# Relative attention: buffers reordered so that the seventh key-major exponential, not the first, waits for the bias stores, and the first key-major tile issued behind two query-major ones

## The chip, the cores and the metric

One Trainium2 chip, eight cores. Each core computes half of one of the four batch elements' output rows (cores 2b and 2b+1 share batch element b; the odd one works on the reversed sequence), with no communication between cores. The metric is the device time in microseconds of the slowest of the eight cores; lower is better.

## The reference, cut to what matters

Six residual layers are chained. The change lies in the fifth, an attention with relative positions on both queries and keys, `x: [4, 1024, 256]` read as 4 sequences with 16 heads of 16 features. In the kernel it covers 512 query rows and 1024 keys per core.

```python
q, k, v = (qkv[0] * scale, qkv[1], qkv[2])
attn = q @ k^T                                       # einsum bhid,bhjd->bhij
idx = clip(j - i, -31, 31) + 31                      # 63 buckets
qL = einsum('bhid,hdm->bhim', q, rpe_k_table)
attn = attn + take_along_axis(qL, idx, -1)
kL = einsum('bhjd,hdm->bhjm', k * scale, rpe_q_table)
attn = attn + swapaxes(take_along_axis(kL, idx, -1), 2, 3)
attn = softmax(attn)
out = attn @ v + (attn summed by bucket) @ rpe_v_table
out = out @ w_proj.T + b_proj
```

## The kernel before, in words

The phase that changes is `rel_attend`, the last part of the relative attention. Its work is ordered by hand: each engine has one program, written as a loop over turns `d` (0 to 47), and semaphores tie the programs together.

**The bias tables.** `Bias` computes, for every query and head, the 96 bias values of a band around the diagonal. They are built in the buffer `Gt` (`a1b_G` in the trace, 24,576 bytes in every partition), and SyncE stores them to DRAM (`a_bias`, L2001) in four groups of four heads, each in four DMAs; from there they are read back in the layout of the scores as `Gx` (L2279 and L2284). `Gt` belongs to an outer, already released pool, so the buffers of `rel_attend` lie over it. What is written there must wait for `bias.wait_out(engine, n)`, which is true once the stores of group n have landed.

**Two passes over the scores.** There are 64 tiles per pass: 4 groups of heads, 4 blocks of 128 queries, 4 heads.
- By query (`by_query(t)`, L2562): scores of 128 queries by 1024 keys in the PSUM buffers `S` (and, for the first 18 tiles, each third one in `ST`). VectorE takes the row maximum (`top`, L2508), ScalarE the exponential of a 192-wide band (`band`, L2450, into `Pb`).
- By key (`by_key(q)`, also L2562): the same scores with keys in partitions, in `ST`. The row maxima, turned and stored in two rows of `Q` (`shift_rows`, L2236, from `a1c_mhl`), are subtracted by the matmul itself. ScalarE takes the exponential of all of it (`probabilities`, L2432, from `ST` into one of 8 slots of `PT`); `values` multiplies `PT` with the values into `PV`.

Turn d does query tiles 2d and 2d+1 and key tiles 2(d-10) and 2(d-10)+1; `JLAG` is 10, so key tiles begin in turn 10, and `values` begins in turn 12 (`VLAG`). On TensorE a turn is: `turn_band` (four transposes, L2594, of the bands), `by_key` of the first key tile, two `by_query`, `turn` (in some turns a transpose: `shift` L2727, `diag` L2735, `back` L2742), `by_key` of the second, `values`. In the turns before 10 one or six matmuls (`fill`, L80) that compute nothing of the output stand where `by_key` is missing, and turn 10 has four of them ahead of its first `by_key`. `ST` holds one key tile, so each `by_key` waits for the exponential of the one before it.

**The first exponential.** `PT` lies partly over `Gt`: slot 0 ends 512 bytes ahead of it, slots 1 to 6 and part of 7 lie on it or just behind. `probabilities(0)` waits for all four `bias.wait_out`.

**Queues.** SyncE issues, in this order: loads of group 0 and 1, bias stores 0 and 1 between them, `load_bias(1)`, bias stores 2 and 3, `load_queries(2)`, and then in the loop over groups `diagonals(0)` (L2314, four gathers from `a_band` to `Dt`, which turn 12's `diag` transposes), `load_bias(2)`, `load_keys(2)`, `load_values(1)`, `load_windows(1)`. GpSimd issues the eight small DMAs `constants(2)` (L2215 to L2220) before its loop over the band stores (`store`, L2370); in the loop stand `shift_rows` for group 0, the sums of the lower part (`lower`, L2379 and L2380) and `left_values`, which waits for `load_values`. Query tiles of group 2 begin in turn 16 and wait for `constants(2)`, `load_queries(2)` and `load_keys(2)`.

Of the kernel before, what the change touches and what calls it, by code (L numbers as in the profile page):

```python
# [29 lines left out]
F16 = mybir.dt.float16  # L30
# [3 lines left out]
P = 128  # L34
# [2099 lines left out]
    return None  # L2134


LAST = ND + 16
FREE = 2 * (ND - JLAG)


def rel_attend(nc, G, A, wpT, BDv, rvd, QKD, END, GD, PW, VD, CST, bias):
# [15 lines left out]
    with ExitStack() as ctx:  # L2157
        sb = lambda n, sh, d=F32: ctx.enter_context(nc.sbuf_tensor(f"a1c_{n}", sh, d))
        ps = lambda n, sh: ctx.enter_context(nc.psum_tensor(f"a1c_{n}", sh, F32))
        PbT = sb("PbT", [BW, RING, 512])  # L2160
        PT = sb("PT", [P, 8, 2 * CW])
        lt = sb("lt", [P, 8, 160])
        Q = [sb(f"Q{n}", [P, 4, CW], F16) for n in range(3)]
        KLt = [sb(f"KL{n}", [P, 4, CW], F16) for n in range(3)]
        KRt = [sb(f"KR{n}", [P, 4, CW], F16) for n in range(3)]
        Gx = sb("Gx", [P, 2, 4, 8, BW])
        identp = sb("identp", [P, P])
        nm = sb("nm", [P, 2, 16])
# [3 lines left out]
        VU = sb("VU", [P, 2, TPB, 4, VW])  # L2172
        Vw = sb("Vw", [BW, 2, NQT, 2, 4, VW])
        Dt = sb("Dt", [P, 2, 4, 4, 64])
        DT = sb("DT", [P, 2, 4, P])
        XOT = sb("XOT", [P, CW])
        rs = sb("rs", [P, 4, 4])
        xo = sb("xo", [P, NQT, D])
        bp = sb("bp", [P, D])
        lsum = sb("lsum", [P, NQT, 6])  # L2180
        SP = ps("S", [P, 2, S])
# [15 lines left out]
        def place(q):  # L2197
            use = (q - FREE) % 3
            return ST[:, :, :].rearrange("p g t -> p (g t)") if q < FREE or use == 0 else SP[:, use - 1, :]

        def tiles(half, p, lo, hi):
            at = 0 if half else CW - (P if lo > p else 0)
            return slice(at + P * lo, at + P * hi)
# [36 lines left out]
        def _(sp):  # L2240
# [7 lines left out]
            def load_queries(n):  # L2248
                for g in range(2):
                    r = 64 * g  # L2250
                    for k, part in enumerate((0, 0, 1)):
                        sp.dma_start(Q[n % 3][r + HD * k:r + HD * k + HD, :, :], features(part, n, 0, CW)
                                     ).then_inc(s[f"q_in{n % 3}"], 16)
                    for e in range(2):
                        sp.dma_start(Q[n % 3][r + 50 + 2 * e:r + 52 + 2 * e, :, :],
                                     bass.AP(END.tensor, (NH * e + 4 * n) * S, [[32 * S, 2], [S, 4], [1, CW]])
                                     ).then_inc(s[f"q_in{n % 3}"], 16)
# [72 lines left out]
            load_bias(1)  # L2330
            bias.store(sp, 2)
            bias.store(sp, 3)
            load_queries(2)
            for n in range(NGRP):
                if n >= 1:
                    shift_rows(sp, n)
                diagonals(n)
                if n + 2 < NGRP:
                    load_bias(n + 2)
                if n == 0:  # L2340
                    load_keys(2)
                    load_values(1)
                    load_windows(1)
                if n >= 1 and n + 2 < NGRP:
                    sp.wait_ge(s["ST"], PER * n)
                    load_keys(n + 2)
                    load_queries(n + 2)
                if 1 <= n and n + 1 < NGRP:
                    load_values(n + 1)
                    load_windows(n + 1)  # L2350
# [4 lines left out]
        def _(pool):  # L2355
# [47 lines left out]
            nc.gpsimd.tensor_tensor(G.xo[:, :, :], G.xo[:, :, :], bp[:, :].unsqueeze(1).to_broadcast([P, NQT, D]),  # L2403
                                    ALU.add).then_inc(s["bias"], 1)
            left_values(0)
            constants(pool, 2)
            for g in range(NGRP * NQT):
                store(g)
                if g == NQT - 1:
                    shift_rows(pool, 0)  # L2410
                if g % 2 == 1:
                    lower(g // 2)
                if g % NQT == 2 and g >= NQT:
                    left_values(g // NQT)

        @block.scalar
        def _(act):
# [4 lines left out]
            def probabilities(q):  # L2422
                if not 0 <= q < NSLOT:
                    return
                if q == 0:
                    for n in range(NGRP):
                        bias.wait_out(act, n)
                act.wait_ge(s["ST"], q + 1)
                if q >= 8:
                    H, j = divmod(q - 8, 16)  # L2430
                    act.wait_ge(s["PV"], 8 * H + 2 * (j // 4) + 2)
                nc.scalar.activation(PT[:, q % 8, 0:SPAN], place(q)[:, 0:SPAN], ACT.Exp).then_inc(s["exp"], 1)  # L2432


            def band(t):
# [124 lines left out]
        def _(pe):  # L2560
# [109 lines left out]
            def values(d):  # L2670
# [15 lines left out]
                for V, lo, hi in cuts:  # L2686
                    lo, hi = max(lo, 0), min(hi, NQT)
                    if lo < hi:
                        for c in range(4):
                            ins = mm(PV[32 * c:32 * c + VW, P * lo:P * hi], V[:, n % 2, J, c, :],  # L2690
                                     PT[:, (4 * p + c) % 8, tiles(half, p, lo, hi)], not begun, w == 7)
                        begun = True
                ins.then_inc(s["PV"], 1)
                if w % 2 == 1:
# [59 lines left out]
            fill(LEAD)  # L2754
            for d in range(LAST):
                turn_band(d)
                if d == JLAG:
                    fill(4)
                by_key(2 * (d - JLAG))
                by_query(2 * d)  # L2760
                by_query(2 * d + 1)
                turn(d)
                if d < JLAG:
                    fill(6 if d == 0 else 1)
                by_key(2 * (d - JLAG) + 1)
                values(d)
# [148 lines left out]
```

## Time and profile before

| | |
|---|---|
| median of 3 runs | 469.68 us (468.80 to 470.43) |
| the profiled execution, time | 470.24 us |
| its span, slowest core (7) | 468.5 us |
| spans of the other cores | 460.3 to 467.7 us |
| busy: TensorE, VectorE, ScalarE, GpSimd | 81%, 70%, 49%, 37% |
| `rel_attend` in the span of core 7 | about 303 to 456 us |

The profile is of one execution of the program on all eight cores. Times in the rows count from the first instruction of the core concerned. Matmuls are pipelined, so a busy TensorE need not be at its peak. "PEclk" is the granted TensorE clock as a share of full speed: 1.00 is 2.4 GHz, 0.50 is 1.2 GHz.

### The profile page before, as it was taken

The page shows a single profiled execution, that of the slowest core. Times are in us where ns is not written, and L with a number is a line of the kernel's source. Part 1 is how long each engine was busy: PE and PEld are TensorE (multiplying, and loading weights), DVE is VectorE, ACT ScalarE, POOL GpSimd, SP SyncE. Part 2 cuts the span into 40 slices and gives each one's busy share as a digit, 9 for nine tenths or more (in the row PEclk, how much of TensorE's full clock was granted, in tenths as well). Part 3 has the DMA queues.
Part 4 walks back from the last instruction along what each step waited for, and adds up shares of the span by engine and source line. Part 5 has one row for each costly group of instructions (what it writes and reads, how often), then busy time and mean ns, then how long its engine had stood idle before and what let it go on. Part 6 is the DMA issues. An engine that isn't in the chain of part 4 may idle for free. (4 is left out here: it accounts for less than half of the span.)

```text
span 468.5 us, 13362 instructions; the slowest of 8 cores (460.3 to 468.5 us)
## 1 busy us (share of the span) xinstructions
PE 379.8 (81%) x5491; PEld 238.2 (51%) x5491; DVE 330.2 (70%) x555; ACT 231.8 (49%) x369; POOL 173.1 (37%) x254
## 2 busy tenths in 40 slices
PE   1699398778999959844489999987799999999953
PEld 1365265434367726523267799744445454453442
DVE  2799785588556767987948668798568887871055
ACT  3687453202555257644222263344356776767732
POOL 3045184000000009921193298876454346434000
PEclk9999889979999979995769999998669999999995
DMA  7920049940300034000003345698864655313001
GB/s 207 258 77 1 1 55 127 133 48 1 91 4 3 1 74 125 1 0 1 1 11 128 120 114 112 145 200 222 202 165 123 150 176 122 114 42 75 1 0 46
DMA packets 52213, 40.78 MB, mean 87 GB/s; under 512 B 30356, under 2 KB 48464, under 8 KB 52088
## 3 DMA queue, kind: packets, MB, share of 16 engines
q1 hardware_dynamic: 50232, 33.19, 32.7%
q0 software_dynamic: 1920, 6.74, 4.2%
q8 instruction: 43, 0.70, 0.7%
q14 instruction: 18, 0.15, 0.1%
HBM read 21.64 MB, written 12.96 MB: 74 GB/s over the span
## 5 line engine op out<-in xcount | busy, mean ns | idle before, releaser
L2508 DVE TENSOR_REDUCE a1c_nm<-a1c_S 128x1 f32<-128x1024 f32 x58 | 68.7, 1219 | 13.4 <-PE a1c_S L2562 13.4
L2432 ACT ACTIVATE a1c_PT<-a1c_ST 128x896 f32<-128x896 f32 x51 | 46.7, 916 | 13.1 <-PE a1c_ST L2562 8.5
L2450 ACT ACTIVATE a1c_Pb<-a1c_S,a1c_nm 128x192 f32<-128x192 f32 (+1 forms) x58 | 24.0, 414 | 27.6 <-DVE a1c_nm L2508 27.6
L1621 POOL TENSOR_SCALAR a1p_edged<-a1p_edged 128x256 f32<-128x256 f32 x1 | 0.8, 847 | 99.4 <-DMA a1p_blk<-in_blk_dram 99.4
L385 DVE TENSOR_TENSOR f_hlo<-f_h,f_hhi 128x512 f16<-128x512 f32 x32 | 30.0, 941 | 7.3 <-ACT f_hhi L249 7.2
L2379 POOL TENSOR_TENSOR a1c_lt<-a1c_lt 128x256 f32<-128x256 f32 (+5 forms) x56 | 31.7, 566 | 4.4
L421 PE MATMUL f_psH<-f_xhi,sw1T 128*128 128x512 f16 x64 | 26.6, 416 | 4.6 <-DVE f_xlo L298 4.6
L243 ACT ACTIVATE f_h<-f_psH,b,a 128x512 f32<-128x512 f32 x32 | 24.8, 774 | 10.8 <-PE f_psH L421 10.5
L440 PE MATMUL f_psY<-sw2T,f_hhi 128*128 128x256 f16 x112 | 26.0, 273 | 4.3 <-DVE f_hlo L385 4.2
L421 PE MATMUL f_psH<-f_xlo,sw1T 128*128 128x512 f16 x64 | 26.6, 415 | 0.0
L855 ACT ACTIVATE a_PT<-a_R 128x1024 f32<-128x1024 f32 x20 | 19.4, 1022 | 13.7 <-PE a_R L1220 11.8
L440 PE MATMUL f_psY<-sw2T,f_hlo 128*128 128x256 f16 x112 | 26.0, 273 | 0.0
L2498 DVE COPY a1c_PbT<-a1c_T 96x512 f32<-96x512 f32 x24 | 16.5, 686 | 13.3 <-PE a1c_T L2594 13.3
L2594 PE MATMUL a1c_T<-ident,a1c_Pb 128*96 128x128 f32 x128 | 22.5, 303 | 3.7 <-ACT a1c_PbT L2456 3.3
L2047 PE MATMUL a1b_sums<-a_TK,a_KL 128*32 128x64 f16 x368 | 24.8, 199 | 0.8 <-issue 0.8
L2047 PEld LDWEIGHTS a1b_sums<-a_TK,a_KL 128*32 128x32 f16 x368 | 24.6, 161 | 0.9 <-issue 0.9
L2562 PE MATMUL a1c_S<-a1c_KR,a1c_Q 54*32 54x512 f16 (+14 forms) x434 | 24.9, 352 | 0.0
L2047 PE MATMUL a1b_sums<-a_TK,a_KH 128*32 128x128 f16 x368 | 24.9, 257 | 0.0
L2047 PEld LDWEIGHTS a1b_sums<-a_TK,a_KH 128*32 128x32 f16 x368 | 24.6, 140 | 0.0
L2562 PE MATMUL a1c_PV<-a1c_PT,a1c_VU 128*17 128x512 f32 (+3 forms) x224 | 24.2, 506 | 0.2 <-ACT a1c_PT L2432 0.2
L2370 POOL DMA_DIRECT2D a_band<-a1c_Pb x16 | 8.9, 558 | 40.0 <-ACT a1c_Pb L2450 39.7
L2562 PE MATMUL a1c_ST<-a1c_Q,a1c_KR 60*128 60x128 f16 (+3 forms) x89 | 21.2, 356 | 1.2 <-ACT a1c_PT L2432 0.5
(393 smaller groups left out, 1058.6 us busy)
## 6 DMA issues: line engine op xcount, KB each, us to landing
a_band<-a1c_Pb POOLq DMA_DIRECT2D x16, 384.0 KB, 3.5
a_bias<-a1b_G SPq DMA_DIRECT2D x16, 192.0 KB, 3.7
a1c_Dt<-a_band SPq DMA_DIRECT2D x16, 126.0 KB, 2.8
a1c_Q<-a_qk SPq DMA_DIRECT2D x24, 64.0 KB
a1c_KL<-a_qk SPq DMA_DIRECT2D x24, 64.0 KB
a1c_KR<-a_qk SPq DMA_DIRECT2D x24, 64.0 KB
a1c_Gx<-a_bias SPq DMA_DIRECT2D x16, 96.0 KB, 2.9
a1c_Gx<-a_bias SPq DMA_DIRECT2D x16, 80.0 KB, 3.6
```

The lines of the kernel that those rows point to most:

```text
L243: nc.scalar.activation(h[:, n % NB, :], psH[:, n % NB, :], ACT.Gelu, bias=G.b1[:, m:m + 1], scale=G.a1[:, m:m + 1]).then_inc(s["h"], 1)
L385: nc.vector.tensor_tensor(hlo[:, n % NB, :], h[:, n % NB, :], hhi[:, n % NB, :], ALU.subtract).then_inc(s["hlo"], 1)
L421: last = nc.tensor.matmul(psH[:, n % NB, :], G.sw1T[:, k, m * P:m * P + P], x[:, i % 2, k, :], start=(k + part == 0), stop=(k == KD - 1 an ...
L440: last = nc.tensor.matmul(psY[:, i % 2, t, :], x[:, n % NB, t * P:t * P + P], G.sw2T[:, m, :], start=(m + part + t % 2 == 0), stop=(m == M ...
L855: nc.scalar.activation(PT[:, n % 2, 2 * a:2 * a + 2, :], R[:, 2 * a:2 * a + 2, :], ACT.Exp, scale=0.25).then_inc(s["sexp"], 1)
L2047: return self.nc.tensor.matmul(out, w, x, start=start, stop=stop, skip_group_check=True)
L2379: add = lambda o, x, y: nc.gpsimd.tensor_tensor(o, x, y, ALU.add)
L2432: nc.scalar.activation(PT[:, q % 8, 0:SPAN], place(q)[:, 0:SPAN], ACT.Exp).then_inc(s["exp"], 1)
L2450: nc.scalar.activation(Pb[:, band_slot(t), w0:GW], own_scores(t)[:, I * P - 32 + w0:I * P - 32 + GW], ACT.Exp, bias=nm[:, n % 2, col:col + ...
L2508: nc.vector.tensor_reduce(nm[:, n % 2, col:col + 1], own_scores(t), AX.X, ALU.max, negate=True).then_inc(s["max"], 1)
L2562: return nc.tensor.matmul(out, w, x, start=start, stop=stop, skip_group_check=True)
L2594: ins = nc.tensor.transpose(T[0:BW, at:at + P], Pb[:, band_slot(t), BW * ch:BW * ch + BW], G.ident[:, :])
```

## The change

Four edits, all in `rel_attend`.

1. `DT`, `XOT`, the third buffers of `Q`, `KL` and `KR`, and `xo` are allocated ahead of `PT`, so they now lie where `PT` lay, and only the first two slots of `PT` overlap `Gt`. `PT`'s slots are numbered two on (`PLACE = 2`), so that key tiles 0 to 5 use slots 2 to 7 and key tile 6 is the first in an overlapping slot. The wait for the bias stores moves from `probabilities(0)` to `probabilities(6)`.
2. Since `Q[2]`, `KL[2]` and `KR[2]` now lie over `Gt`, what is written to them waits for all bias stores: on SyncE `load_queries(2)` moves behind `diagonals(0)` and `load_bias(2)`, with a wait; on GpSimd `constants(2)` moves behind the first four band stores, `shift_rows` and `lower(1)`, with a wait.
3. In turn 10 TensorE issues `by_key(0)` behind the two `by_query` instead of ahead of them.
4. The four filling matmuls of turn 10 are gone.

```diff
+PLACE = 2
+OVER_BIAS = 8 - PLACE
...
         PbT = sb("PbT", [BW, RING, 512])
+        DT = sb("DT", [P, 2, 4, P])
+        XOT = sb("XOT", [P, CW])
+        third = [sb(f"{n}2", [P, 4, CW], F16) for n in ("Q", "KL", "KR")]
+        xo = sb("xo", [P, NQT, D])
         PT = sb("PT", [P, 8, 2 * CW])
         lt = sb("lt", [P, 8, 160])
-        Q = [sb(f"Q{n}", [P, 4, CW], F16) for n in range(3)]
-        KLt = [sb(f"KL{n}", [P, 4, CW], F16) for n in range(3)]
-        KRt = [sb(f"KR{n}", [P, 4, CW], F16) for n in range(3)]
+        Q, KLt, KRt = [[sb(f"{n}{k}", [P, 4, CW], F16) for k in range(2)] + [last] for n, last in zip(("Q", "KL", "KR"), third)]
...
             bias.store(sp, 2)
             bias.store(sp, 3)
-            load_queries(2)
             for n in range(NGRP):
...
                 if n == 0:
+                    for m in range(2, NGRP):
+                        bias.wait_out(sp, m)
+                    load_queries(2)
                     load_keys(2)
...
             left_values(0)
-            constants(pool, 2)
             for g in range(NGRP * NQT):
...
                 if g % 2 == 1:
                     lower(g // 2)
+                if g == NQT - 1:
+                    for n in range(NGRP):
+                        bias.wait_out(pool, n)
+                    constants(pool, 2)
...
-                if q == 0:
+                if q == OVER_BIAS:
                     for n in range(NGRP):
                         bias.wait_out(act, n)
...
-                nc.scalar.activation(PT[:, q % 8, 0:SPAN], place(q)[:, 0:SPAN], ACT.Exp).then_inc(s["exp"], 1)
+                nc.scalar.activation(PT[:, (q + PLACE) % 8, 0:SPAN], place(q)[:, 0:SPAN], ACT.Exp).then_inc(s["exp"], 1)
...
-                                     PT[:, (4 * p + c) % 8, tiles(half, p, lo, hi)], not begun, w == 7)
+                                     PT[:, (4 * p + c + PLACE) % 8, tiles(half, p, lo, hi)], not begun, w == 7)
...
                 turn_band(d)
-                if d == JLAG:
-                    fill(4)
-                by_key(2 * (d - JLAG))
+                if d != JLAG:
+                    by_key(2 * (d - JLAG))
                 by_query(2 * d)
                 by_query(2 * d + 1)
+                if d == JLAG:
+                    by_key(0)
                 turn(d)
```

**TensorE, turn 10, before.** `L80` is the filling matmul, `a1c_ST<-a1c_Q` a matmul of a key tile, `a1c_S<-a1c_KR` and `a1c_S<-a1c_KL` those of a query tile; the second and third query matmuls of each tile are like the first.

```order
L2594 MATMUL a1c_T<-ident,a1c_Pb 96x128 x3
L80 MATMUL a1c_PV<-ternary 128x512 x4
L2562 MATMUL a1c_ST<-a1c_Q,a1c_KL 128x384 [waits a0_Fe,a0_norm]
L2562 MATMUL a1c_ST<-a1c_Q,a1c_KR 128x512
L2562 MATMUL a1c_S<-a1c_KR,a1c_Q 32x320 [waits a0_norm]
```

**TensorE, turn 10, now**, from the last transpose of the bands to the second key tile.

```order
L2600 MATMUL a1c_T<-ident,a1c_Pb 96x128 x3
L2568 MATMUL a1c_S<-a1c_KR,a1c_Q 32x320 [waits a0_norm]
```

and, behind the second query tile,

```order
L2568 MATMUL a1c_S<-a1c_Gx,a1c_identp 32x96 x4
L2568 MATMUL a1c_ST<-a1c_Q,a1c_KL 128x384 [waits a0_Fe,a0_norm]
L2568 MATMUL a1c_ST<-a1c_Q,a1c_KR 128x512
L2568 MATMUL a1c_ST<-a1c_Q,a1c_KL 128x384 [waits a0_o2]
L2568 MATMUL a1c_ST<-a1c_Q,a1c_KR 128x512
```

The first two key tiles now stand next to each other, the second still behind the first exponential (its wait, printed `a0_o2`), and both query tiles stand ahead of the first wait for the shift rows (printed `a0_Fe`).

**SyncE, behind the last bias store, before.** The queries of group 2 stand ahead of the gathers of the diagonals.

```order
L2001 DMA a_bias<-a1b_G 16x4x768 x3
L2252 DMA a1c_Q<-a_qk 16x4x512 x3
L2255 DMA a1c_Q<-a_ends 2x4x512 x2
L2252 DMA a1c_Q<-a_qk 16x4x512 x3
L2255 DMA a1c_Q<-a_ends 2x4x512 x2
L2314 DMA a1c_Dt<-a_band 128x4x63 [waits a0t_w_in]
```

**SyncE, the same place, now.**

```order
L2001 DMA a_bias<-a1b_G 16x4x768 x3
L2315 DMA a1c_Dt<-a_band 128x4x63 [waits a0t_w_in]
L2315 DMA a1c_Dt<-a_band 128x4x63 x3
L2280 DMA a1c_Gx<-a_bias 32x8x96 [waits a0_back,a0_pooled]
```

The gathers and the ten loads of `Gx` move up by the ten DMAs of `load_queries(2)`, which stands behind them now, ahead of `load_keys(2)`.

## Rows read from the trace of the kernel before

**Rows 1.** Spans and mean granted clock of the two slowest cores.

```profile
core 5: 467.7 us, clock 0.904
core 7: 468.5 us, clock 0.915
```

**Rows 2.** ScalarE, core 7, in order: start us, busy us, instruction, [idle before <-releaser].

```profile
329.29 0.39 ACT L2450 ACTIVATE a1c_Pb<-a1c_S,a1c_nm 128x160 f32<-128x160 f32 x1 [0.74 <-DVE a1c_nm L2508]
333.80 0.92 ACT L2432 ACTIVATE a1c_PT<-a1c_ST 128x896 f32<-128x896 f32 x1 [4.12 <-DMA a_bias<-a1b_G]
...
335.41 0.92 ACT L2432 ACTIVATE a1c_PT<-a1c_ST 128x896 f32<-128x896 f32 x1 [0.39 <-PE a1c_ST L2562]
```

**Rows 3.** TensorE, core 7: the filling matmuls and the first two key tiles.

```profile
328.77 1.91 PE L80 MATMUL a1c_PV<-ternary 128*128 128x512 f16 x4
331.15 0.32 PE L2562 MATMUL a1c_ST<-a1c_Q,a1c_KL 60*128 60x384 f16 x1 [0.46 <-DMA a1c_Q<-a1c_mhl]
...
334.77 0.50 PE L2562 MATMUL a1c_ST<-a1c_Q,a1c_KL 60*128 60x384 f16 x1 [2.35 <-ACT a1c_PT L2432]
```

**Rows 4.** TensorE, core 7, turn 11: first matmul of each query tile, and the next turn's first transposes.

```profile
336.93 0.44 PE L2562 MATMUL a1c_S<-a1c_KR,a1c_Q 54*32 54x320 f16 x2
...
337.65 0.47 PE L2562 MATMUL a1c_S<-a1c_KR,a1c_Q 54*32 54x320 f16 x2
...
339.08 1.09 PE L2594 MATMUL a1c_T<-ident,a1c_Pb 128*96 128x128 f32 x4
```

**Rows 5.** Core 5: first key tile on TensorE, first exponential on ScalarE.

```profile
330.35 0.47 PE L2562 MATMUL a1c_ST<-a1c_Q,a1c_KL 60*128 60x384 f16 x1 [2.67 <-DMA a1c_Q<-a1c_mhl]
```

```profile
333.42 0.92 ACT L2432 ACTIVATE a1c_PT<-a1c_ST 128x896 f32<-128x896 f32 x1 [5.53 <-DMA a_bias<-a1b_G]
```

**Rows 6.** SyncE's queue, core 7: start us, us over all of a row.

```profile
330.93 1.88 SPq L2252 DMA_DIRECT2D a1c_Q<-a_qk  x3
...
335.73 2.02 SPq L2314 DMA_DIRECT2D a1c_Dt<-a_band  x4
337.84 5.02 SPq L2279 DMA_DIRECT2D a1c_Gx<-a_bias  x8
...
351.14 0.36 SPq L2266 DMA_DIRECT2D a1c_KR<-a_ends  x1
```

**Rows 7.** TensorE, cores 1 and 7: turn 12's transposes of the gathered diagonals.

```profile
340.26 1.08 PE L2735 MATMUL a1c_T<-ident,a1c_Dt 128*128 128x128 f32 x4 [0.45 <-DMA a1c_Dt<-a_band]
```

```profile
342.63 1.11 PE L2735 MATMUL a1c_T<-ident,a1c_Dt 128*128 128x128 f32 x4
```

**Rows 8.** GpSimd, core 7: one of the eight constants' DMAs, fifth and sixth band stores.

```profile
306.35 0.58 POOL L2215 DMA_DIRECT2D a1c_Q<-a_consts  x1
...
333.17 0.56 POOL L2370 DMA_DIRECT2D a_band<-a1c_Pb  x1
341.05 0.54 POOL L2370 DMA_DIRECT2D a_band<-a1c_Pb  x1 [7.32 <-ACT a1c_Pb L2450]
```

**Rows 9.** Core 7: first matmuls of group 2's first query tile (turn 16).

```profile
358.86 0.41 PE L2562 MATMUL a1c_S<-a1c_KR,a1c_Q 54*32 54x448 f16 x8
```

**Rows 10.** DMA issues of 300 to 356 us: count, KB each, median us to landing.

```profile
a1c_VU<-a_values SPq DMA_DIRECT2D x1, 272.0 KB, 4.3
```

**Rows 11.** TensorE, core 7: first product with the values (turn 12); transposes that begin turns 13, 20, 21.

```profile
344.21 1.48 PE L2562 MATMUL a1c_PV<-a1c_PT,a1c_VL 128*17 128x384 f32 x8
345.62 1.09 PE L2594 MATMUL a1c_T<-ident,a1c_Pb 128*96 128x128 f32 x4
...
372.67 0.64 PE L2594 MATMUL a1c_T<-ident,a1c_Pb 128*96 128x128 f32 x4
...
376.13 0.64 PE L2594 MATMUL a1c_T<-ident,a1c_Pb 128*96 128x128 f32 x4
```

**Rows 12.** Core 7 by stretches: us, PE busy (x), PEclk, DMA share, GB/s.

```profile
344.00:348.00 4.00, 4.00 (x45) 0.50 0.60 154
348.00:352.00 4.00, 4.00 (x101) 1.00 0.38 100
```

More of the change, by code:

```diff
@@ L2174, in rel_attend @@
         Dt = sb("Dt", [P, 2, 4, 4, 64])
-        DT = sb("DT", [P, 2, 4, P])
-        XOT = sb("XOT", [P, CW])
         rs = sb("rs", [P, 4, 4])
-        xo = sb("xo", [P, NQT, D])
         bp = sb("bp", [P, D])
```

## The prediction

> **What bounds the kernel now.** I read the spans of the cores first: core 7 is the slowest, core 5 is 0.8 us behind it [rows 1]. The page's chain of waits names only the last phase of the program, which the change doesn't touch, so I looked in the changed phase for the wait that ends last, engine by engine around 330 us, where the first exponential by key falls. On ScalarE that exponential starts at 333.80, after 4.12 us of idling that a bias store ends [rows 2]. On TensorE its input was there much earlier: the first key tile was issued at 331.15, as soon as the shift rows had landed, and behind it TensorE stood still 2.35 us, released by that same exponential [rows 3]. So three things meet in turn 10: the shift rows (landed at 331.15), the bias stores (landed at 333.80), and the loop "key tile, exponential, key tile" through the single buffer `ST`. The reader should see that the last of them, the stores, sets the pace, and that the next one is only some 2.6 us ahead of it.
>
> Behind it TensorE has hardly a gap: it is busy throughout both stretches about 348 us, at half its full clock (1.2 GHz) ahead of 348 and at full clock (2.4 GHz) after it [rows 12]. So a start that is earlier stays earlier unless something with a fixed time (a DMA, the clock) comes in between. The profiled execution took 470.24 us, 0.56 more than the median of the runs, 469.68; my sums are made against the 470.24 and moved to the median at the end.
>
> **The first exponential without the stores.** It then starts when the first key tile is done. From a key tile's start to its exponential's takes 335.41 - 334.77 = 0.64 us at the half clock [rows 2, 3]. The shift rows come from GpSimd's queue, behind instructions that don't move, so I keep their landing: 331.15 + 0.64 = 331.79 in place of 333.80, a gain of **2.0 us** on core 7. On core 5: 330.35 + 0.64 = 330.99 in place of 333.42, a gain of 2.4 [rows 5]. Everything behind it is the old loop: next key tile 0.97 us after the exponential's start, its exponential 0.64 after that, both ways.
>
> **The two query tiles ahead of the key tile.** They must fit in ahead of 331.15 or they hold back what they were to fill. The first follows the bands' transposes, where the fillings stood, at 328.77 [rows 3]. The second waits for band tile 19, done at 329.29 + 0.39 = 329.68 [rows 2]. One query tile takes 337.65 - 336.93 = 0.72 us at half clock from its start to the next one's, somewhat more to its own end [rows 4]. So the second ends at about 330.6, half a microsecond before the shift rows. Cost nothing; the cover is TensorE's wait for the shift rows. If it were gone (shift rows landing at 330), the cost would be that half microsecond. The benefit is that the maxima and bands of turn 10 are ready before the first exponential, which on core 7 they were anyway: zero there.
>
> **The four filling matmuls.** 1.91 us of TensorE that ended at 330.7, all inside the same wait [rows 3]. As time on the path: nothing. What they may do is to the clock. The first key tile ran at full clock just behind them (0.32 us) and the second, behind the 2.35 us gap, at half (0.50) [rows 3]. Without them I take the first at half clock, which the 0.64 already holds. The second key tile already ran at the half clock with the fillings, so by then their effect had gone. Value taken: zero, bounds below.
>
> The Trainium skill, "TensorE: Matmul & The Clock Gate", Part 1, speaks against taking them out: "the default state is throttled, and activity releases the throttle." By that rule the four are activity, and without them the half clock lasts at least over the stretch in which they had lifted it; by the trace nothing on the path lies in that stretch but one key tile, 0.2 us.
>
> **The clock behind turn 12.** Turn 12 took 345.62 - 339.08 = 6.54 us at half clock, turn 20, with the same kinds of work at full clock, 376.13 - 372.67 = 3.46 [rows 4, 11]. So a microsecond at the half clock does 0.53 of one at the full, and each one more costs 0.47. The clock rose at 348, 3.8 us after the first product with the values at 344.21 [rows 11, 12]. If the rise keeps its absolute time while the work comes 2.0 us earlier, 2.0 x 0.47 = 0.9 us of the gain is lost. If it comes right with the first product (342.2), 3.8 x 0.47 = 1.8 us are won in addition. I take it as moving with the work (0), which lies between, since the slowest core is the slowest in part because its rise is late, and with eight cores there will be such a one again.
>
> **SyncE.** `load_queries(2)` takes from 330.93 to 335.73, 4.8 us [rows 6], and only changes places with the gathers of the diagonals and the loads of `Gx`. The last key DMA of group 2 ends at 351.5 as before [rows 6]. The new wait, for stores that land at 333.80, is reached behind the gathers (2.0 us) and the ten loads of `Gx` (5.0 for eight of them), so not before 338: nothing [rows 6]. The gathers go from 335.73 to 330.93; they read the first four band stores, which stand ahead of the shift rows in GpSimd's queue, so they were out well before those landed at 331.15. That matters: on core 1 the transposes of the diagonals already waited 0.45 us for them, on core 7 they ran at 342.63 with no slack that I can see [rows 7]. With issue ending at 333.0 and 4.3 us to landing, as the values' load took [rows 10], they are there by 337.3, and are wanted at 340.6. Left where they were, they would have eaten most of the gain.
>
> What has a fixed time next is group 2's keys: issued by 351.5, and if they take the 4.3 us of the values' load behind them [rows 10], landed at 355.8; the first query tile that needs them starts at 358.86 [rows 9], 356.9 in the new order. 1.1 us of slack left.
>
> **GpSimd.** `constants(2)`, eight DMAs of 0.58 us = 4.6 us [rows 8], leaves 306 and comes back at 333.17, with a wait to 333.80. Queued behind it are the fifth band store, at 333.17 before and 338.4 now, and the sixth, which waited until 341.05 for its bands after 7.32 us idle [rows 8] and is wanted at 339.0 now: 7.3 - 2.0 - 5.2 = 0.1 us left over. `lower(2)` starts as early as it can. Cost nothing. At the front the first band store comes up to 1.6 us earlier, which nobody waits for.
>
> **Sum.** 2.0 + 0 + 0 + 0 = 2.0 us off core 7: 466.5, with core 5 at 465.3. Time 468.2 by the profiled execution, **467.7 against the median**, -0.42%. About 0.3% (1.4 us) is what a measurement of this kernel can tell from no change.
>
> **The rivals.**
> - *The clock takes it back* (chance 0.15, no measurable change). The rise stays where it was, at 348, or falls one such step later on the slowest core. Price: 0.9 us at the fixed time, so 469.68 - 1.1 = 468.6. For it: the rise came 3.8 us after the first product, so it doesn't follow the work closely. Against it: the products and diagonals, the dense work of these turns, come earlier too.
> - *The next DMA is late* (0.10, no change). If the keys of group 2 take half as long again to land as the values' load did, 6.5 us, they hold turn 16 until 358.0 in place of 356.9: gain cut to 0.9, 468.8. For it: the queue is full up to 351.5 and nothing in it gets earlier. Against it: the DMA engines are less busy there than anywhere in these turns, 0.38 of the time [rows 12].
> - *The half clock lasts longer: slower* (0.07). Without the four fillings and with TensorE's fill of small matmuls in turn 10, the clock would not rise behind turn 12 but later. The gain is gone from 2.0 / 0.47 = 4.3 us more of half clock, and the kernel is slower by over 0.3% from 7.2 us: a rise at 353 in place of 346 in the new order. At 8 us: 469.68 - 2.0 + 3.8 = 471.5. Against it: turns 11 to 13 ran at half clock before, and products alone brought the rise; the fillings were 13 us gone by then. By the rule of the Trainium skill named above the fillings' loss would count for this rival.
> - *The change doesn't do what it says* (0.02). If the shift rows landed with the stores, since both go through the same DMA engines, the first key tile would only move the wait: 469.7. The rows say that they landed 2.65 us apart.
>
> **How the numbers follow.** Forecast 0.66: gain of 1.4 to 3.5 us, in which most of the clock term's bounds (1.1 to 3.8) and the different cores lie (its own range 466.2 to 468.3). The range reaches from there over the first two rivals: 466.2 to 469.3. Above lie the slower case and the worst of the no-change ones (0.13), below it some 0.05. Faster 0.66; within 0.3% the first two rivals and the last, 0.26; slower 0.07 and a little for what I have not seen, 0.08.
>
> **What would show it.** In the new profile: the first exponential starts 0.6 to 0.7 us after the first key tile and is released by TensorE, on all cores; the seventh doesn't wait for a store; no row of the diagonals' transposes waits for a DMA; the first query tile of group 2 shows no DMA ahead of it and lies some 2 us earlier; turn 13 begins near 343.6 on the slowest core. Wrong would be: the first key tile later than 331.5 of the same count (query tiles or shift rows in its way); half clock beyond 349; GpSimd's `lower` sums in front of a transpose; spans of cores 7 and 5 unchanged.

## The result and the profile after

The changed kernel takes **468.58 us** (median of 20 runs, 466.08 to 469.48) where the kernel before took 470.25 (20 runs beside it). The ratio is 0.9962, with a 95% interval of 0.9944 to 0.9981: 0.9 to 2.6 us faster. A second measurement, e1 below, gives 0.9933 (0.9910 to 0.9955). The forecast was 467.7 us against a median of 469.68, a ratio of 0.9958: inside the first interval, and just above the end of the second.

The profiled execution took 469.29 us, against 470.24 before, and its slowest core is again core 7. The view of the cores:

```profile
core 5: 463.5 us, clock 0.920
core 7: 467.6 us, clock 0.910
```

These two lines, beside [rows 1], don't show the gain as it is. TensorE's first matmul of the changed phase (`PV<-ident`, `L2751` before and `L2757` now) starts on core 7 at 302.93 before and at 304.74 in this execution:

```profile
304.74 0.63 PE L2757 MATMUL a1c_PV<-ident 128*128 128x128 f32 x4
```

The 1.81 us between them arose in the stages ahead, which the change doesn't touch; over the cores of these two executions this start lies anywhere from 296.7 to 304.7. So from here on a time with a plus sign is counted from that matmul of the same core. By it [rows 2] puts the first exponential of core 7 at +30.87 and [rows 9] the first query tile of group 2 at +55.93.

ScalarE, core 7, in order of time (start us, busy us, instruction, idle before and its releaser):

```profile
330.03 0.40 ACT L2456 ACTIVATE a1c_Pb<-a1c_S,a1c_nm 128x160 f32<-128x160 f32 x1 [0.74 <-DVE a1c_nm L2514]
333.65 0.92 ACT L2438 ACTIVATE a1c_PT<-a1c_ST 128x896 f32<-128x896 f32 x1 [3.23 <-PE a1c_ST L2568]
...
335.27 0.92 ACT L2438 ACTIVATE a1c_PT<-a1c_ST 128x896 f32<-128x896 f32 x1 [0.39 <-PE a1c_ST L2568]
...
346.64 0.92 ACT L2438 ACTIVATE a1c_PT<-a1c_ST 128x896 f32<-128x896 f32 x1 [0.97 <-PE a1c_ST L2568]
```

The first exponential stands where [rows 2] had it behind a bias store; its releaser is now TensorE, and it starts at +28.91. The idle time ahead of it is still 3.23 us: what shrank is not the wait as such but the part of it behind the first key tile. The last row is the seventh exponential, which has the bias wait now, and no DMA is its releaser.

TensorE, core 7, the rows that answer to [rows 3, 7, 9, 11]:

```profile
330.47 0.31 PE L2568 MATMUL a1c_S<-a1c_KR,a1c_Q 54*32 54x320 f16 x2 [0.56 <-ACT a1c_Pb L2456]
...
333.01 0.47 PE L2568 MATMUL a1c_ST<-a1c_Q,a1c_KL 60*128 60x384 f16 x1 [1.97 <-DMA a1c_Q<-a1c_mhl]
...
334.63 0.50 PE L2568 MATMUL a1c_ST<-a1c_Q,a1c_KL 60*128 60x384 f16 x1 [1.01 <-ACT a1c_PT L2438]
...
342.49 1.11 PE L2741 MATMUL a1c_T<-ident,a1c_Dt 128*128 128x128 f32 x4
...
344.08 1.48 PE L2568 MATMUL a1c_PV<-a1c_PT,a1c_VL 128*17 128x384 f32 x8
345.49 0.70 PE L2600 MATMUL a1c_T<-ident,a1c_Pb 128*96 128x128 f32 x4
...
358.01 0.41 PE L2568 MATMUL a1c_S<-a1c_KR,a1c_Q 54*32 54x448 f16 x8
```

The reader should see four things. The second query tile of turn 10 (330.47) is done well ahead of the shift rows. The first key tile waits for those rows, 1.97 us, and starts at +28.27 (+28.22 before): they landed as they did. The gap between the first two key tiles is 1.01 us instead of 2.35. The diagonals' transposes at 342.49 wait for nothing. The first product comes at +39.34 (+41.28 before), turn 13 at +40.75 (+42.69), the first query tile of group 2 at +53.27 (+55.93). So 1.94 us are won by turn 13 and **2.66** by group 2, 0.7 more than went in.

Where the 0.7 comes from is in the stretches of core 7 (us; PE, PEld, DVE, ACT and POOL busy; PEclk; DMA share; GB/s):

```profile
343.00:345.50 2.50, 2.50 (x15) 0.50 (x13) 1.25 (x2) 1.86 (x4) 2.34 (x3) 0.50 1.00 333
345.50:345.80 0.30, 0.30 (x6) 0.30 (x3) 0.00 (x0) 0.17 (x1) 0.25 (x1) 0.73 0.93 342
```

The clock rises at 345.65, +40.9, and rose at 348.0 before [rows 12], +45.1. On this core the rise came 4.2 us earlier while the work came 1.9 earlier.

SyncE's queue and GpSimd, core 7, for [rows 6, 8]:

```profile
332.10 2.33 SPq L2315 DMA_DIRECT2D a1c_Dt<-a_band  x4
334.53 3.89 SPq L2280 DMA_DIRECT2D a1c_Gx<-a_bias  x8
...
339.49 2.57 SPq L2253 DMA_DIRECT2D a1c_Q<-a_qk  x3
...
352.23 0.60 SPq L2267 DMA_DIRECT2D a1c_KR<-a_ends  x1
```

```profile
335.18 0.58 POOL L2216 DMA_DIRECT2D a1c_Q<-a_consts  x1 [0.49 <-issue]
...
339.64 0.60 POOL L2373 DMA_DIRECT2D a_band<-a1c_Pb  x1
340.90 0.57 POOL L2373 DMA_DIRECT2D a_band<-a1c_Pb  x1 [0.66 <-ACT a1c_Pb L2456]
```

The gathers of the diagonals go out at +27.4 to +29.7 (from +32.8 before), and the last key DMA of group 2 is issued by +48.1 (+48.6 before). GpSimd has 0.66 us to spare between the constants and the sixth band store.

In most executions of e5 to e12 some of the cores ran at a lower granted clock, which lengthens any kernel there (in e9, cores 2 and 3 at 0.866 and 0.867 span 471 and 472 us, the others 462 to 465), so the times and ratios of e5 to e12 tell little. What can be compared is the **mean span**: the mean over the four cores of a die (0 to 3 or 4 to 7), in the executions in which each of the four had a clock above 0.9, less the same of the kernel before on that chip. It is a mean over cores, not the slowest core. Its 95% interval is worked out with a die in an execution as one value; in e7, e8 and e9 there are only three such values.

### The profile page after: what moved, and what is told of

Read it like the earlier page. It is cut to its first block and busy times, and to the rows that moved or that the text cites. A ratio compares the mean times of both kernels' runs of the same rounds, so it can differ in the third digit from the quotient of the medians.

```text
span 467.6 us, 13357 instructions; the slowest of 8 cores (460.6 to 467.6 us)
## 1 busy us (share of the span) xinstructions
PE 380.2 (81%) x5487; PEld 238.5 (51%) x5487; DVE 329.4 (70%) x555; ACT 231.9 (50%) x369; POOL 173.4 (37%) x254
## 5 line engine op out<-in xcount | busy, mean ns | idle before, releaser
L2568 PE MATMUL a1c_S<-a1c_KR,a1c_Q 54*32 54x512 f16 (+13 forms) x434 | 24.3, 340 | 1.0 <-ACT a1c_Pb L2456 1.0
L2600 PE MATMUL a1c_T<-ident,a1c_Pb 128*96 128x128 f32 x128 | 21.2, 290 | 3.8 <-ACT a1c_PbT L2462 3.2
L2024 POOL TENSOR_TENSOR a1b_G<-a1b_G,a1b_low 64x512 f32<-64x512 f32 (+1 forms) x16 | 20.6, 1287 | 3.9 <-DVE a1b_G L2039 2.6
```

The costliest lines, as they stand in the source:

```text
L2024: self.nc.gpsimd.tensor_tensor(self.place_of(u), self.place_of(u), self.low_of(u), ALU.add).then_inc(self.s["low_added"], 1)
L2568: return nc.tensor.matmul(out, w, x, start=start, stop=stop, skip_group_check=True)
L2600: ins = nc.tensor.transpose(T[0:BW, at:at + P], Pb[:, band_slot(t), BW * ch:BW * ch + BW], G.ident[:, :])
```

## The experiments

The theory is that of the prediction: what counts is when the first exponential can start; the two query tiles and the fillings add nothing, and the gathers must go first or they take the gain. One rival says that the order of the tiles carries part of the gain, another that the clock does. The first four kernels run on one chip, against 27 runs of the kernel before (469.3 us).

**e1, the changed kernel again.**

> The changed kernel, unchanged, as the base for the others of this chip. Both theories: ratio to the kernel before 0.996 (0.994 to 0.998), first exponential 0.64 us behind the first key tile.

465.93 us, ratio 0.9933 (0.9910 to 0.9955), a little below the 0.994 that was the least expected. Mean span -2.1 us (±0.5). The mean over the cores falls by what the sum says; the median time falls by 3.4 us here and by 1.7 in the first measurement, whose intervals overlap.

**e2, key tile first:** the changed kernel, but in turn 10 the first key tile is issued ahead of the query tiles, as before.

```diff
-                if d != JLAG:
-                    by_key(2 * (d - JLAG))
+                by_key(2 * (d - JLAG))
                 by_query(2 * d)
                 by_query(2 * d + 1)
-                if d == JLAG:
-                    by_key(0)
```

> The changed kernel with the first key tile back ahead of the two query tiles of turn 10. Theory A (the gain is the wait for the bias stores that is gone): the key tile starts when the shift rows land, at the same time; the two query tiles then follow it, their maxima (1.2 us each) come later than the first exponential, so the bands of turn 10 and the second exponential are late by some 0.4 to 1.0 us: slower than the changed kernel by 0.5 to 1 us, 0.1 to 0.2%. Theory B (the gain is the order of TensorE's work, query tiles in the gap): slower by all of the gain, 1.7 to 2 us, back at the kernel before.

467.65 us, ratio 0.9970 (0.9951 to 0.9989): slower than e1, with a mean span 0.8 us longer (±0.5), as theory A of the expectation had it. ScalarE, core 4:

```profile
330.18 0.92 ACT L2438 ACTIVATE a1c_PT<-a1c_ST 128x896 f32<-128x896 f32 x1 [2.98 <-PE a1c_ST L2568]
332.34 0.42 ACT L2456 ACTIVATE a1c_Pb<-a1c_S,a1c_nm 128x192 f32<-128x192 f32 x1 [1.25 <-DVE a1c_nm L2514]
332.66 0.91 ACT L2438 ACTIVATE a1c_PT<-a1c_ST 128x896 f32<-128x896 f32 x1
```

and TensorE there:

```profile
329.55 0.44 PE L2568 MATMUL a1c_ST<-a1c_Q,a1c_KL 60*128 60x384 f16 x1 [3.43 <-DMA a1c_Q<-a1c_mhl]
...
330.07 0.45 PE L2568 MATMUL a1c_S<-a1c_KR,a1c_Q 54*32 54x320 f16 x2
...
331.68 0.50 PE L2568 MATMUL a1c_ST<-a1c_Q,a1c_KL 60*128 60x384 f16 x1
```

TensorE stands idle 3.43 us for the shift rows, and the query tiles then run on the path, between the first two key tiles. VectorE's maximum over the turn's first query tile is late, the exponential of the bands waits 1.25 us for it, and the second exponential by key is queued behind that: it starts 2.48 us after the first, on seven of the eight cores (2.12 on core 6), against 1.61 in the changed kernel. Some 0.5 of these 0.87 us are TensorE's own: with the query tiles in between, the second key tile starts 1.50 us after the first exponential (331.68 - 330.18), in the changed kernel 0.98 (334.63 - 333.65). The rest is the band's. The prediction's zero falls in this point and the rival on the order holds: some 0.9 us of the gain needs the new order.

**e3, queries before diagonals:** the changed kernel with `load_queries(2)` and its wait at their old place in SyncE's queue.

```diff
             bias.store(sp, 3)
+            for m in range(2, NGRP):
+                bias.wait_out(sp, m)
+            load_queries(2)
             for n in range(NGRP):
...
                 if n == 0:
-                    for m in range(2, NGRP):
-                        bias.wait_out(sp, m)
-                    load_queries(2)
                     load_keys(2)
```

> The changed kernel with SyncE's load of group 2's queries (and its wait for the bias stores) back ahead of the gathers of the diagonals. The stores land near 333.8, ten loads take 4.8 us, so the gathers are issued from 338.6 to 340.6 and land about 4.3 us later, at 345; turn 12's transposes want them at 340.6. Theory A with the prediction's claim on the gathers: TensorE waits some 3 to 4.5 us for the gathers in turn 12, slower than the changed kernel by 2 to 4 us and no faster than the kernel before (ratio 1.000 to 1.005). Rival (the gathers had slack all along): ratio as the changed kernel, 0.996.

473.09 us, ratio 1.0084 (1.0055 to 1.0113): slower than the kernel before, and by the mean span 6.1 us (±0.9) slower than e1, where 2 to 4 were expected. SyncE's queue and then TensorE, core 0:

```profile
328.00 1.25 SPq L2253 DMA_DIRECT2D a1c_Q<-a_qk  x3
...
331.84 3.18 SPq L2315 DMA_DIRECT2D a1c_Dt<-a_band  x4
335.11 4.34 SPq L2280 DMA_DIRECT2D a1c_Gx<-a_bias  x8
```

```profile
340.40 1.09 PE L2741 MATMUL a1c_T<-ident,a1c_Dt 128*128 128x128 f32 x4 [4.84 <-DMA a1c_Dt<-a_band]
```

The gathers end their issue at 335.02 and release TensorE at 340.40, 5.4 us later, having stood in front of eight loads of `Gx`. The waits at this row are 3.20 to 5.73 us over the cores. And the clock makes it worse: the rise comes at +44.6 to +52.0, where the changed kernel has it by +41.8.

**e4, fillings back:** the changed kernel with `fill(4)` between the query tiles and the first key tile of turn 10.

```diff
                 if d == JLAG:
+                    fill(4)
                     by_key(0)
```

> The changed kernel with the four filling matmuls back, behind the two query tiles and ahead of the first key tile. They take 0.9 us at full clock or 1.9 at half, in a gap of 1 to 2 us ahead of the key tile. Prediction's term (fillings are worth nothing): same time as the changed kernel, within 0.1%; on a core at half clock the key tile may come up to 0.9 us late. Rival (they keep the clock up): the half clock begins later or is lifted on some cores in turns 10 to 12, the low stretch is shorter than the 13 to 14 us of now, and the kernel is faster by 0.2% or more.

466.47 us, ratio 0.9947 (0.9925 to 0.9969), mean span 0.2 us below e1's (±0.6): no difference that can be told. TensorE, core 4, and its stretches:

```profile
325.91 1.04 PE L80 MATMUL a1c_PV<-ternary 128*128 128x512 f16 x4
327.41 0.32 PE L2568 MATMUL a1c_ST<-a1c_Q,a1c_KL 60*128 60x384 f16 x1 [0.46 <-DMA a1c_Q<-a1c_mhl]
328.81 0.33 PE L2568 MATMUL a1c_ST<-a1c_Q,a1c_KL 60*128 60x384 f16 x1 [1.01 <-ACT a1c_PT L2438]
```

```profile
330.00:330.40 0.40, 0.19 (x2) 0.10 (x2) 0.40 (x1) 0.40 (x2) 0.27 (x1) 1.00 0.90 162
330.40:331.00 0.60, 0.60 (x22) 0.41 (x24) 0.10 (x1) 0.43 (x2) 0.60 (x2) 0.56 1.23 192
```

Both first key tiles run at full clock (0.32 and 0.33 us). The clock falls at +30.8 to +31.8 on all cores, where it did so at +27.6 to +28.2 in e1, and rises where it did, +41.0 to +42.0, on seven of them (+38.3 on core 5). The second exponential follows the first by 1.40 us instead of 1.61. In the profile the first product and the maxima of group 1 come 0.5 us earlier in the mean, which the times can't resolve. So the rival's shorter half clock came (10.2 or 10.3 us on seven cores), and its 0.2% of time didn't show.

The table gives means over the eight cores of the profiled executions, in us from the phase's start; the maxima are the transpose `T<-ident,nm` of group 1, some 13 us behind the rise of the clock, and the rise is read off stretches of 0.2 us, core by core.

| kernel | 1st exponential | 2nd exponential | 1st product | clock rises | maxima |
|---|---|---|---|---|---|
| before | 30.2 | 31.9 | 40.8 | 41.2 to 41.6 (5 cores), 44.2 to 45.0 (3) | 55.6 |
| changed | 28.5 | 30.1 | 38.9 | 40.8 to 41.8 | 54.0 |
| e1, again | 28.6 | 30.2 | 39.0 | 41.2 to 41.8 | 54.2 |
| e2, key tile first | 28.7 | 31.2 | 40.0 | 41.4 to 42.0 (6), 44.4 (2) | 55.1 |
| e3, queries before | 28.5 | 30.0 | 43.6 | 44.6 to 52.0 | 59.5 |
| e4, fillings back | 28.6 | 30.0 | 38.5 | 38.4 (1), 41.0 to 42.0 (7) | 53.7 |

The next four run on another chip (kernel before 478.69 us, mean span 465.2).

**e5, the kernel before without its fillings.**

```diff
-                if d == JLAG:
-                    fill(4)
```

> The kernel before with nothing changed but the four filling matmuls of turn 10 taken out. Prediction's term: worth nothing, ratio 1.000 within 0.15%. Rival (they keep the clock up, as the fillings put back into the changed kernel shortened its low stretch from 13.7 to 10.2 us): on the cores where they stand at full clock nothing changes in time, on those where they lift the clock (three of eight before) the low stretch loses its lifted piece; 0 to 1 us slower.

Ratio 1.0002 (0.9963 to 1.0041); mean span -0.6 us (±1.2). Taking the fillings out costs nothing that shows. The rise lies at +41.3 to +41.7 on three cores and at +44.1 to +45.1 on five; with one profiled execution of each, that it is five and not three says nothing.

**e6, the kernel before, with the bias wait at the second exponential.** No buffer moves: the first exponential writes the slot of `PT` that doesn't overlap `Gt`.

```diff
-                if q == 0:
+                if q == 1:
```

> The kernel before with the wait for the bias stores at the second exponential in place of the first (slot 0 of PT ends ahead of the bias buffer, so no buffer moves). Theory A: the first exponential comes 0.65 us behind the first key tile, 1 to 2 us earlier; the second waits for the band ahead of it, whose maximum comes 2.5 us behind the key tile, and comes 0.5 us earlier than before; then the gathers of the diagonals, issued at the same time as before, hold turn 12 at 40 us behind the phase's start. Gain 0 to 0.5 us, ratio 0.999 to 1.000. Rival (only the first exponential's wait counted, nothing behind it binds): gain as the changed kernel, 0.995.

478.19 us; mean span -1.0 us (±1.8), so that neither no gain nor the whole of it is ruled out by the times. TensorE, core 3:

```profile
340.89 1.09 PE L2735 MATMUL a1c_T<-ident,a1c_Dt 128*128 128x128 f32 x4 [2.01 <-DMA a1c_Dt<-a_band]
```

The first exponential starts at +27.9 to +28.6 on cores 0 to 3, 2 us earlier than before, but the diagonals' transposes wait 1.25 to 2.01 us there for gathers that still stand behind `load_queries(2)`, and the first product is at +40.6 to +41.9, no earlier than before. The clock rises at +44.8 to +48.8 on these four cores. This is the plain test of the sentence "Left where they were, they would have eaten most of the gain": by the first product, they have eaten all of it.

**e7, e6 with the gathers first.**

```diff
             bias.store(sp, 3)
-            load_queries(2)
             for n in range(NGRP):
...
                 if n == 0:
+                    load_queries(2)
                     load_keys(2)
```

> As the one before, and SyncE's gathers of the diagonals and loads of Gx ahead of group 2's queries (no wait needed, as the buffers lie where they lay). Theory A: turn 12 no longer waits for the gathers on any core; gain 0.5 to 0.7 us by the second exponential, more on the cores that waited; ratio 0.998, between e6 and the changed kernel. Rival (the gathers never mattered): same as e6.

475.54 us; mean span -2.4 us (±0.8). No transposes of diagonals wait for a DMA on any core. The first product comes at +40.2 and +39.9 on cores 0 and 1, whose mean clock is above 0.9 (in the changed kernel at 38.9 in the mean, in e2, with the same order of tiles, at 40.0), and at +37.0 to +39.0 on the others. Nothing of `PT` is moved here, and no constants.

**e8, more fillings:** the changed kernel with `fill(6)` ahead of `by_key(0)` and `fill(3)` in each of turns 11 and 12.

```diff
                 if d == JLAG:
+                    fill(6)
                     by_key(0)
                 turn(d)
...
+                elif d == JLAG + 1:
+                    fill(3)
+                elif d == JLAG + 2:
+                    fill(3)
```

> The changed kernel with six filling matmuls ahead of the first key tile and three each in turns 11 and 12, behind their query tiles, which compute nothing of the output. If the clock is what the turns 10 to 12 lose by: low stretch 0 to 7 us in place of 13.7, turn 12 begins values 1 to 2 us earlier, faster than the changed kernel by 0.2 to 0.6%. If fillings only cost time: each is 0.22 us at full clock and 0.43 at half, three in each of two turns on the path, slower by 1.3 to 2.6 us.

475.82 us, ratio 0.9958 (0.9930 to 0.9985); mean span -3.0 us (±1.9). In the profile the half clock lasts 0 to 10.3 us of the phase's first 56, 3.4 or 6.8 on six of the cores, where the changed kernel has it for 13.6 or 13.7 on seven.

The last four run on a third chip (kernel before 477.66 us, mean span 464.1). No ratio is given for them.

**e9, the changed kernel a third time.**

> The changed kernel once more, as the base for the three beside it: ratio 0.993 to 0.996.

475.55 us; mean span -1.5 us (±2.2), so by itself this run tells nothing. Again the clock is at half for 13.6 or 13.7 us on every core, and the first exponential follows the first key tile by 0.43 to 0.65.

**e10, the kernel of e7 again.**

> The kernel before with the wait at the second exponential and the gathers of the diagonals ahead of group 2's queries, on another chip than the first time, where its undisturbed cores came out 2.4 (+-0.6) us below the kernel before, as much as the changed kernel. Theory A (second exponential 1.3 us earlier than in the kernel before, 0.5 later than in the changed one): ratio 0.996 to 0.998. Rival (the gathers' place is the whole of it, and the buffers needn't have moved): 0.993 to 0.995, no different from the changed kernel.

475.42 us; mean span -0.8 us (±1.0). e7 and e10 are the same kernel and differ by 1.6 us, too far apart for one figure: that this kernel is faster than before is likely, and whether it is as fast as the change stays open.

**e11, the kernel of e8 again.**

> Six, three and three fillings in turns 10, 11 and 12, again. In its first profile the part behind the phase's start took 161.4 us on the mean core against 163.2 for the changed kernel, with 0 to 10 us of half clock against 13.7. If that holds: ratio 0.989 to 0.992, faster than the changed kernel by 0.3 to 0.4%. If it was the sample: 0.993 to 0.996.

475.4 us, mean span -2.2 us (±1.3). The profiled execution took 465.33 us. Two stretches of its core 4 and then of the changed kernel's core 4, both with the phase starting 300.4 to 300.9 (columns as above):

```profile
328.00:336.00 8.00, 6.10 (x61) 2.65 (x59) 4.10 (x4) 3.94 (x7) 6.72 (x15) 0.79 0.98 178
336.00:344.00 8.00, 7.34 (x139) 3.73 (x137) 5.84 (x6) 5.90 (x10) 6.77 (x12) 1.00 1.07 246
```

```profile
328.00:336.00 8.00, 6.51 (x59) 3.07 (x59) 4.12 (x5) 4.92 (x8) 6.99 (x15) 0.50 0.94 167
336.00:344.00 8.00, 7.78 (x114) 3.91 (x117) 4.51 (x5) 4.08 (x7) 6.07 (x10) 0.66 1.13 246
```

The clock is at half for 3.4 us of the phase's first 56 on every core, and the maxima of group 1 are at +51.8 to +52.8, in the mean 52.2 against the changed kernel's 54.0. So the fillings do buy clock, and some 1.8 us are gained up to there.

**e12, fewer of them:** `fill(2)` and `fill(1)` in turns 11 and 12.

> Six, two and one fillings: three fewer than in the one before, 0.7 us less of TensorE's time at full clock in turns 11 and 12 (0.22 us each), of which the rows of a core at full clock in both kernels say 0.65 us was on the path. If the clock stays up as often: faster than e11 by up to 0.1%. If it falls more often: low stretch 7 to 10 us, slower than e11 by 0.1 to 0.3%, still faster than the changed kernel.

474.57 us; mean span -0.9 us (±1.5). Half clock lasted 0 to 3.5 us on four cores and 10.2 or 10.3 on the other four. Against e11 the interval holds both signs, so neither of the two expectations is decided.

## Why the prediction came out as it did

The direction and the size of the whole held: -0.38% measured, -0.42% forecast (-0.67% in e1). The main term, the wait for the stores, was right. Two other steps were wrong, and neither shows much in the total. The value of the order was in the sum already, under another term. The clock took 0.2 to 1.0 us from five cores and gave 0.3 to 0.7 to three, so that its zero is right only as a mean of the two, by luck.

- **The first exponential.** "It then starts when the first key tile is done": it does, 0.64 us after it on core 7 as the sum had it, 0.43 to 0.65 over the cores. A gain of 2.0 was forecast on core 7: 30.87 - 28.91 = 1.96. The shift rows landed where they had (+28.22, now +28.27). The mean over the cores is 30.2 - 28.5 = 1.7. That the change does what it says is shown by the releaser in ScalarE's row.
- **The query tiles: "Cost nothing" held, "zero there" failed.** They ran inside the wait for the shift rows. But the benefit was put at zero since the maxima "on core 7 ... were anyway" ready before the first exponential; they were ready because the stores held that exponential back, and that wait is what the change takes out. In the same paragraph on the first exponential the second was let follow at the old distance, "Everything behind it is the old loop", which only the new order provides. e2 shows the term: 0.87 us on the way to the second exponential, 0.9 at the first product (39.95 against 39.03), 0.8 (±0.5) in the mean span. The sum stayed right because it had the old distance in it.
- **The clock behind turn 12: "I take it as moving with the work (0)" failed.** It moves with the work on no group of cores. On the five cores of before that had risen by +41.6, it stayed within 0.5 us: on core 2 the first product came 2.06 us earlier (+40.29 to +38.23) and the rise at +41.8 instead of +41.6, so that only 1.30 was left at the maxima (+54.97 to +53.67). The price forecast for this, 0.47 for each us, gives 2.26 x 0.47 = 1.1; 0.76 is measured. That is the first rival, "The clock takes it back", on these cores. On the three late cores (1, 5 and 7, rise at +44.2 to +45.0) it came 2.8 to 4.2 us earlier and gave more than the work had won: 0.7 us on core 7. Over the eight cores 0.2 us are lost in the mean: the first product comes 1.8 us earlier, the maxima 1.6. The stretch of the rise on core 2 (all engines, as above) and on core 5 (TensorE alone), both of the kernel before:

```profile
342.20:342.40 0.20, 0.20 (x5) 0.06 (x2) 0.00 (x0) 0.20 (x2) 0.20 (x1) 0.80 0.51 129
```

```profile
347.01:347.21 0.20, 0.20 (x10) 0.68 0.92 302
```

  The phase starts at 300.65 and 302.21 there, so these are +41.6 and +44.9. Cores 5 and 7 are the slowest, and the time is that of the slowest. In e1 and e9 too no core is late. What the profile of before had said is [rows 12] alone, core 7, and one look at another core's stretches would have shown the two groups. What brings the late cores in can be read from all 56 cores of the profiled executions of before, changed, e1, e2, e4, e5 and e9. On all 44 whose first product came by +40.38 the clock rose by +42.0, on all 8 whose first product came at +40.87 or later it rose at +44.1 or later, and of the 4 between them two did the one and two the other. The three late cores of before are those whose stores released the first exponential last (+30.4 to +31.2, the others by +30.1). With that wait gone the first product comes by +39.9 on every core of the changed kernel, e1 and e9. That late products and a late rise go together is shown by this; why isn't.
- **The fillings: "Value taken: zero"** stands within what the times can tell, before (e5, mean span -0.6 ± 1.2) and after (e4, 0.9947 against 0.9933). Of the two halves of its reason, the first was half wrong: with them "their effect had gone" by the second key tile before, behind a gap of 2.35 us [rows 3], though not on every core (on core 6 of before the second key tile took 0.33 us, full clock); in the changed kernel the gap is 1.01, and with them the second key tile still runs at full clock (0.33 us). The Trainium skill, "TensorE: Matmul & The Clock Gate", Part 1, has it that activity releases the throttle; e4 agrees in that the fall came some 3 us later with the fillings, and e11 in that half clock shrank to 3.4 us with twelve of them. At the maxima it is worth 0.5 us in e4's profile and 1.8 in e11's.
- **The gathers.** That moving them matters was right and its size was too small. Without the move the gain is gone at the first product (e6); with the move undone but its wait kept (e3), the kernel is 6.1 us slower than changed and 4.0 slower than before, since two things follow: the transposes wait up to 5.73 us, and the clock rises 3 to 10 us later. At the first product it is 4.6 us behind e1, at the maxima 5.3. The "4.3 us to landing" was rough: it is 3.7 in the median of the four on core 7 of the changed kernel, shown below, and in e3 they release TensorE 5.4 us after the end of their issue.
- **The other queues.** The first query tile of group 2 waits for no DMA on any core, as forecast; that rival (0.10) didn't come about. GpSimd had 0.66 us to spare where 0.1 was forecast.
- **"Turn 13 begins near 343.6"**: 345.49 - 1.81 = 343.68 in the count of before.

DMA issues of the changed kernel, core 7, 300 to 356 us (count, KB each, median us to landing):

```profile
a1c_Dt<-a_band SPq DMA_DIRECT2D x4, 126.0 KB, 3.7
```

What stays open is whether more fillings (e8, e11) beat the changed kernel, since their mean spans, -3.0 ± 1.9 and -2.2 ± 1.3, hold the changed kernel's -2.1 and -1.5 too, and whether the smaller edit of e7 and e10 (no moved buffers) is as good.

## What to carry to other kernels

When a wait is taken out, list what ran inside it: the two query tiles, priced at zero because they were done in the stores' wait, were worth some 0.9 us once it was gone. Move the next DMA of the chain together with it: here the early exponential alone (e6) gained nothing by the first product, as gathers 2 us too late took it all. And on a program whose time is that of its slowest core, read a clock step on all cores before putting a price on it, since some cores can lose by it and the slowest win.

## What the runs showed of the hardware

TensorE was nearly always busy and its clock stayed at half. Core 2 of the kernel before (stretch; TensorE busy; granted clock; DMA share; GB/s):

```profile
329.00:342.00 13.00, 12.40 (x154) 0.50 0.89 206
```

and of the changed kernel, the same stretch and that of the rise:

```profile
329.00:342.00 13.00, 12.01 (x119) 0.50 1.08 196
342.40:342.60 0.20, 0.20 (x20) 0.50 0.97 354
342.60:342.80 0.20, 0.20 (x25) 0.69 0.82 269
```

12.40 of 13 us busy at 0.50, with the small matmuls of turns 10 to 12 and the first products at the end of it, and then a rise within 0.2 us. And for like work, the rise of a core came by +42.0 or not before +44.1, in the kernel before, the changed one, e1, e2, e4, e5 and e9 alike. On the cores where it had come by +41.6, a first product 0.8 to 2.1 us earlier shifted it by 0.5 us at most.

Gathers of 126 KB each were ready without a wait 8.1 us after the end of their issue in the changed kernel, and 5.4 us after it they were just landing in e3, on a queue with eight loads of `Gx` behind them.
